# Running sums of a mixer block as prefix sums on GpSimd with eight tokens to a partition, and a new place for tile 0's one-hots

## What was changed

A sequence's 1024 tokens are laid out with eight tokens in a row to a partition, so a block holds four of each partition's eight, and two blocks make a sequence. The running sums are then additions along the tiles on GpSimd, in place, from the first tile of the sequence to the last; one small matmul for each sequence with a strictly triangular matrix gives every partition the sum of the partitions before it, and GpSimd adds that offset and multiplies the divisor with q's factor. The mixer has five stages instead of four, which begin in two of three slots; ten blocks of the first expert layer run ahead instead of eight. Gate and up are made with the features on the partitions (one matmul of 512 columns each), so that the transposes of h and their copies fall away. VectorE no longer makes the divisor from PSUM, and it builds tile 0's one-hots between tile 0's weighted one-hots and those of tiles 1 to 3. Some tiles share memory: half and quarter lie in vw, picked in pair, tail in x_t.

```diff
     NT = x.shape[0] // P
     NB = NT // TPB
-    x_dram = x.rearrange("(t p) d -> p t d", p=P)
-    out_dram = out.rearrange("(t p) d -> p t d", p=P)
+    TPS = 2 * TPB
+    x_dram = x.rearrange("(s p t) d -> p s t d", p=P, t=TPS)
+    out_dram = out.rearrange("(s p t) d -> p s t d", p=P, t=TPS)
...
-        picked = sb("picked", [P, 2, TPB * H, K])
-        wkv = sb("wkv", [P, 2, 2, TPB, P])
+        wkv = sb("wkv", [P, 4, 2, TPB, P])
...
-        q_exp = sb("q_exp", [P, 2, TPB, P])
-        prior = sb("prior", [P, 4, 2, P])
-        sum_kv = sb("sum_kv", [P, TPB * P])
-        y = sb("y", [P, TPB, P])
-        s_gate = sb("s_gate", [P, TPB, P])
+        q_exp = sb("q_exp", [P, 4, TPB, P])
+        offset = sb("offset", [P, 2, P])
+        s_gate = sb("s_gate", [P, TPB * P])
...
             dve.memset(carrier[:, carried[0] % 16:carried[0] % 16 + 1], 0.0)
-        AHEAD = NB // 2
+        AHEAD = 10
         SLOTS = 2 * NB
         order = [(0, m) for m in range(AHEAD)]
         for m in range(NB - AHEAD):
             order += [(1, m), (0, AHEAD + m)]
         order += [(1, m) for m in range(NB - AHEAD, NB)]
-        mix_slot = [min(2 * m + 1, m + AHEAD + 1) for m in range(NB)]
+        mix_slots = []
+        for m in range(NB):
+            begin = m + m // 2 + 1
+            divide = begin + 5 if m % 2 and m < NB - 1 else begin + 4
+            mix_slots += [[begin, begin + 1, begin + 2, divide, divide + 1]]
...
+        def dram_rows(dram, m):
+            return dram[:, m // 2, (m % 2) * TPB:(m % 2 + 1) * TPB, :]
...
+        def totalled(n):
+
+            return [m // 2 for m in mixed(n, 2) if m % 2]
...
+        def prefix_steps(m):
+
+            return 7 * (m // 2) + (7 if m % 2 else 3)
+
...
-            def running_sums(m):
-
-                odd = m % 2
-                pe.wait_ge(kv_d, m + 1)
-                pe.wait_ge(prior_d, 3 * m + 3)
-                for ch in range(2):
-                    o = empty("sums", m, ch)
-                    for t in range(TPB):
-                        tile_no = TPB * odd + t
-                        dst = o[:, t * P:(t + 1) * P]
-                        mm = pe.matmul(dst, tri[:], wkv[:, odd, ch, t, :], start=True, stop=tile_no == 0)
-                        if tile_no:
-                            before = wkv[:, odd, ch, 0, :] if tile_no == 1 else prior[:, PRIOR[tile_no - 2], ch, :]
-                            mm = pe.matmul(dst, ones[:], before, start=False, stop=True)
-                    mm.then_inc(sum_mm, 1)
+            def sequence_offset(seq):
+
+                pe.wait_ge(prefix_d, 7 * seq + 7)
+                o = empty("off", seq)
+                pe.matmul(o[:, 0:2 * P].rearrange("p (c d) -> p c d", c=2), tri[:], wkv[:, (2 * seq + 1) % 4, :, TPB - 1, :],
+                          start=True, stop=True).then_inc(off_mm, 1)
             def turn_y(m):
-                pe.wait_ge(y_d, 3 * m + 3)
-                flip(empty("yt", m), y).then_inc(yt_mm, 1)
+                pe.wait_ge(y_d, 2 * m + 2)
+                flip(empty("yt", m), wkv[:, m % 4, 0]).then_inc(yt_mm, 1)
             def gate_and_up(m):
                 pe.wait_ge(yt_out, m + 1)
                 for kind, w in (("g", 1), ("u", 0)):
-                    o = empty(kind, m)
-                    for t in range(TPB):
-                        tok = slice(t * P, (t + 1) * P)
-                        mm = pe.matmul(o[:, tok], flipped[:, tok], w_sw[:, w * P:(w + 1) * P], start=True, stop=True)
-                    mm.then_inc(uv_mm, 1)
-
-            def turn_h(m):
+                    pe.matmul(empty(kind, m), w_sw[:, w * P:(w + 1) * P], flipped[:], start=True,
+                              stop=True).then_inc(uv_mm, 1)
+
+            def mix_out(m):
                 pe.wait_ge(h_d, m + 1)
-                flip(empty("ht", m), s_gate).then_inc(ht_mm, 1)
-
-            def mix_out(m):
-                pe.wait_ge(ht_out, m + 1)
                 o = empty("o", m)
                 for t in range(TPB):
                     tok = slice(t * P, (t + 1) * P)
-                    mm = pe.matmul(o[:, tok], flipped[:, tok], w_o[:], start=True, stop=True)
+                    mm = pe.matmul(o[:, tok], s_gate[:, tok], w_o[:], start=True, stop=True)
                 mm.then_inc(o_mm, 1)
             def sims(n, t, odd):
...
             def body(n, cur, nxt, second, odd):
-                for m in mixed(n, 3):
+                for m in mixed(n, 4):
                     turn_y(m)
                 if nxt:
                     sims(n + 1, 2, 1 - odd)
                 if cur:
                     experts_down(n, 1, odd)
-                for m in mixed(n, 3):
+                for m in mixed(n, 4):
                     gate_and_up(m)
                 if cur:
...
                     gates(n, 1)
                     experts_up(n, 0, odd)
                     experts_down(n, 2, odd)
-                for m in mixed(n, 3):
-                    turn_h(m)
...
                 if cur:
                     gates(n, 3)
-                for m in mixed(n, 3):
+                for m in mixed(n, 4):
                     mix_out(m)
-                for m in mixed(n, 2):
-                    running_sums(m)
+                for seq in totalled(n):
+                    sequence_offset(seq)
                 if cur:
                     experts_up(n, 2, odd)
                 for m in mixed(n, 0):
...
             def take_turned(m, odd):
                 act.wait_ge(xt_d, m + 1)
                 act.copy(xs[:, odd, 0, :], bank("turn", m)).then_inc(xcp_d, 1)
-                wait(act, xlo_d, m)
+                wait(act, res_d, m - 2)
                 act.copy(x_t[:], bank("turn", m)).then_inc(xcp_d, 1)
             def take_residual(n):
                 act.wait_ge(up_mm, 4 * n + 4)
-                wait(act, res_d, n)
-                act.activation(flat(tail), flat(acc[:]), ACT.Copy, scale=0.5).then_inc(acc_out, 1)
+                act.wait_ge(xlo_d, min(n + 3, SLOTS))
+                act.activation(tail[:], flat(acc[:]), ACT.Copy, scale=0.5).then_inc(acc_out, 1)
...
-            def take_sum(m):
-                act.wait_ge(sum_mm, 2 * m + 2)
-                wait(act, y_d, 3 * m)
-                act.copy(sum_kv[:], bank("sums", m, 1)).then_inc(sum_out, 1)
+                act.activation(flat(q_exp[:, buf]), flat(q_exp[:, buf]), ACT.Copy, bias=1.0).then_inc(eq_d, 1)
+
+            def take_offset(seq):
+                act.wait_ge(off_mm, seq + 1)
+                wait(act, share_d, 6 * seq)
+                o = bank("off", seq)
+                act.activation(offset[:, 0, :], o[:, 0:P], ACT.Copy, bias=CUM_EPS).then_inc(off_out, 1)
+                act.copy(offset[:, 1, :], o[:, P:2 * P]).then_inc(off_out, 1)
             def take_y(m):
                 act.wait_ge(yt_mm, m + 1)
-                act.wait_ge(qkv_mm, 3 * mixed_by(mix_slot[m] + 2, 0))
-                wait(act, o_mm, m)
+                act.wait_ge(qkv_mm, 3 * mixed_by(mix_slots[m][4] - 1, 0))
+                wait(act, uv_mm, 2 * m)
                 act.copy(flipped[:], bank("yt", m)).then_inc(yt_out, 1)
             def take_gate(m):
                 act.wait_ge(uv_mm, 2 * m + 1)
-                wait(act, ht_mm, m)
-                act.activation(flat(s_gate), bank("g", m), ACT.Silu).then_inc(silu_d, 1)
-
-            def take_h(m):
...
             pool.memset(mhalf[:], -0.5).then_inc(pconst, 1)
             pool.memset(ones[:], 1.0).then_inc(pconst, 1)
             pool.wait_ge(pconst, 2)
-            pool.affine_select(out=tri[:], in_=ones[:], compare_op=ALU.is_ge, fill=0.0, base=0,
+            pool.affine_select(out=tri[:], in_=ones[:], compare_op=ALU.is_ge, fill=0.0, base=-1,
                                pattern=[[1, P]], channel_multiplier=-1).then_inc(pconst, 1)
             pool.affine_select(out=ident[:], in_=ones[:], compare_op=ALU.is_equal, fill=0.0, base=0,
...
             def weigh_values(m):
-                odd = m % 2
+                buf = m % 4
                 pool.wait_ge(ek_d, 4 * m + 4)
                 pool.wait_ge(qkv_out, 3 * m + 3)
-                pool.tensor_tensor(wkv[:, odd, 1], wkv[:, odd, 1], wkv[:, odd, 0], ALU.mult).then_inc(kv_d, 1)
+                pool.tensor_tensor(wkv[:, buf, 1], wkv[:, buf, 1], wkv[:, buf, 0], ALU.mult).then_inc(kv_d, 1)
+
+            def prefixes(m):
+
+                buf = m % 4
                 pool.wait_ge(kv_d, m + 1)
-                wait(pool, sum_mm, 2 * m)
-                first = TPB - 1 if odd else 0
-                for t in range(first, first + 3):
-                    wait(pool, prior_d, 3 * m + t - first)
-                    pool.tensor_tensor(prior[:, PRIOR[t]], prior[:, PRIOR[t - 1]] if t else wkv[:, odd, :, 0, :],
-                                       wkv[:, odd, :, t - first + 1 - odd, :], ALU.add).then_inc(prior_d, 1)
+                done = prefix_steps(m - 1) if m else 0
+                for t in range(0 if m % 2 else 1, TPB):
```

(134 more changed lines are left out.)

32 lines of the change are left out of this document (13 added, 19 removed).

## The program it belongs to

```python
def _L0_attn_ref(x, w_qkv, w_swiglu, w_out):
    qkv = jnp.einsum('btd,ed->bte', rms_norm(x), w_qkv)
    q, k, v = jnp.split(qkv, 3, axis=-1)
    q = rms_norm(q)
    k = rms_norm(k)
    w = jnp.exp(k)
    kv = w * v
    w = jnp.cumsum(w, axis=1)
    kv = jnp.cumsum(kv, axis=1)
    y = kv / (w + 1e-06)
    y = jax.nn.sigmoid(q) * y
    uv = jnp.einsum('bte,fe->btf', y, w_swiglu)
    u, g = jnp.split(uv, 2, axis=-1)
    return x + jnp.einsum('btd,ed->bte', u * jax.nn.silu(g), w_out)
...
x = x + 0.5 * _L0_ffn_ref(_layernorm(x, axis=-1), ...)
x = x + _L0_attn_ref(_layernorm(x, axis=-1), L0_attn_w_qkv, L0_attn_w_swiglu, L0_attn_w_out)
x = x + 0.5 * _L0_ffn_ref(_layernorm(x, axis=-1), ...)
```

## Baseline

| | |
|---|---|
| median of the runs | 1629.46 us |
| profiled execution, own time | 1627.54 us |
| its span | 1625.8 us |
| PE (TensorE matmul) busy | 1551.1 us (95%) |
| DVE (VectorE) busy | 1557.3 us (96%) |
| ACT (ScalarE) busy | 1056.3 us (65%) |
| POOL (GpSimd) busy | 424.2 us (26%) |
| chain that ended last, share of the span | PE 55%, DVE 30%, issue 6%, ACT 3%, DMA 3% |
| mean granted clock of TensorE | 0.989 |

### Profiler output for the unedited kernel

One profiled execution on the slowest core, in us unless ns is written; L12 is line 12 of the kernel. 1 busy time (PEld: TensorE's weight loads), 2 busy tenths in 40 slices (PEclk: granted clock), 3 DMA queues, 4 the chain that ended last, 5 costly groups with the idle time before them and its releaser, 6 DMA issues.

```text
span 1625.8 us, 54606 instructions
## 1 busy us (share of the span) xinstructions
PE 1551.1 (95%) x21680; PEld 1400.6 (86%) x21680; DVE 1557.3 (96%) x6012; ACT 1056.3 (65%) x2852; POOL 424.2 (26%) x335
## 2 busy tenths in 40 slices
PE   2999999999999999999999999999999999999997
PEld 1788899888988988889888989889988998888987
DVE  5999999999999999999999999999999999999994
ACT  4467676666756666666675877778777855555631
POOL 4111222322123231232312234322432233111101
PEclk8999999999999999999999999999999999999999
DMA  6111101111101111001111011110111011111011
GB/s 181 28 28 28 28 2 28 28 28 28 28 3 35 28 35 28 22 15 28 35 28 34 8 22 35 28 34 2 28 35 28 8 28 34 34 35 34 14 26 37
DMA packets 34095, 48.60 MB, mean 30 GB/s; under 512 B 4528, under 2 KB 14896, under 8 KB 33712
## 3 DMA queue, kind: packets, MB, share of 16 engines
q1 hardware_dynamic: 33840, 45.11, 12.0%
HBM read 7.34 MB, written 4.19 MB: 7 GB/s over the span
## 4 chain that ended last, share of the span: by engine, by line
PE 55%; DVE 30%; issue 6%; ACT 3%; DMA 3%; SPq 2%; POOL 1%; POOLq 0%; DVEq 0%; ACTq 0%
PE acc L528 16%; PE gate L517 9%; DVE sg L1125 5%; PE stream L493 4%; PE stream L494 4%; PE stream L495 4%; DVE idx_y L980 3%; DVE hot_b L1115 3%; PE stream L431 3%; DMA vbd<-vw 2%; DVE cand_x L962 2%; DVE top_y L967 2%; DVE pos L1006 2%; DVE idx_x L976 2%; PE acc L532 2%
## 5 line engine op out<-in xcount | busy, mean ns | idle before, releaser
L528 PE MATMUL acc<-upw,sg 128*128 128x128 f32 x4096 | 485.8, 277 | 0.0
L528 PEld LDWEIGHTS acc<-upw,sg 128*128 128x128 f32 x4096 | 470.6, 193 | 2.2
L612 ACT ACTIVATE sg<-stream 128x512 f32<-128x512 f32 x512 | 305.6, 597 | 213.3 <-PE stream L495 186.4
L493 PE MATMUL stream<-xs,down 128*128 128x128 f16 x2048 | 351.2, 220 | 7.6 <-DVE x_all L1152 6.0
L494 PE MATMUL stream<-xs,down 128*128 128x128 f16 x2048 | 351.0, 219 | 0.0
L495 PE MATMUL stream<-xs,down 128*128 128x128 f16 x2048 | 351.0, 219 | 0.0
L1125 DVE TENSOR_TENSOR sg<-sg,gate 128x1024 f32<-128x1024 f32 x256 | 305.2, 1208 | 30.9 <-PE gate L517 30.9
L517 PEld LDWEIGHTS gate<-vbd,hot_b 128*128 128x128 f16 x8192 | 258.3, 99 | 45.1 <-DMA vbd<-vw 38.2
L517 PE MATMUL gate<-vbd,hot_b 128*128 128x64 f16 x8192 | 266.3, 194 | 30.5 <-DMA vbd<-vw 21.7
L1115 DVE TENSOR_TENSOR hot_b<-iota_b,b 128x4096 f16<-128x4096 f16 x128 | 292.4, 2304 | 0.0
L915 POOL TENSOR_TENSOR x_all<-x_all,tail 128x512 f32<-128x512 f32 x32 | 40.6, 1270 | 788.1 <-DVE hot_b L1115 759.6
(11 more groups left out here) (146 smaller groups left out, 2798.6 us busy)
## 6 DMA issues: line engine op xcount, KB each, us to landing
vbd<-vw SPq DMA_DIRECT2D x128, 192.0 KB, 3.8
vbd<-vw SPq DMA_DIRECT2D x128, 64.0 KB, 2.0
out<-x_all SPq DMA_DIRECT2D x16, 256.0 KB, 2.9
sg<-down_t SPq DMA_DIRECT2D x1, 1024.0 KB, 7.7
x_all<-x SPq DMA_DIRECT2D x1, 512.0 KB, 4.1
sg<-w_gu_t SPq DMA_DIRECT2D x1, 256.0 KB, 5.4
w_qkv<-w_qkv_t SPq DMA_DIRECT2D x1, 192.0 KB, 3.7
sg<-w_queries SPq DMA_DIRECT2D x1, 128.0 KB, 4.0
```

The source lines that it names most:

```text
L493: pe.matmul(o, down[:, 0, e], xs[:, odd, 0, tok], start=True, stop=False)
L528: pe.matmul(acc[:, t, :], sg[:, t % 2, a, :], upw[:, a, :], start=(a == 0), stop=False)
L612: act.activation(sg[:, t % 2, 4 * j:4 * j + 4, :].rearrange("p a t -> p (a t)"), bank(f"down {t}", m, j), ACT.Silu).then_inc(dn_out, 1)
```

## Forecast, written ahead of the run

VectorE was taken to bound most stages, TensorE only where a mixer block runs in every slot. 1629.5 - 10.9 (divisor) - 18 (idling) = 1600.6 us; forecast 1601, 1587 to 1619 for 8 in 10, faster 0.88.

## Measured

Run time stayed within half a per cent, up by 0.46%.

The changed kernel takes 1635.12 us (median of six runs, 1633.3 to 1637.4) against 1628.22 for the kernel before: a ratio of 1.0046, 95% interval 1.0033 to 1.0059. It is slower by half a per cent, where the forecast had it 1.7% faster.

What follows compares the result with a forecast made beforehand.

Steps and rivals of the forecast that it cites:

- TensorE's load goes, so VectorE's idling goes: Between start and end, where VectorE idles 29.9 us: with TensorE no longer filling any slot, about 18 us should go.
- VectorE loses 10.9 us: On VectorE only the divisor goes, 10.9 us; reciprocal, product, gate and residual stay.
- 61 us more on an engine that is busy 26%: GpSimd gets three passes per block, each about 1274 ns, so about 61 us more on an engine busy 26%.
- 85 us off TensorE: Running sums: triangular and all-ones matmuls go, 47.6 + 37.1 us in two rows; eight small offset matmuls come.
- The one-hots' new place costs nothing by itself: Tile 0's one-hots moved: no VectorE cost; tile 0's gate operand earlier, transfers of tiles 1 to 3 2.3 us later.
- The strongest way to the other side: GpSimd passes precede normalisation; late rows and transfers stall TensorE, then VectorE, over 1 us in 32 slots: near 1640; slower 0.08.

## Afterwards

### Why the prediction was wrong

The change took much work off TensorE, little off VectorE, and gave GpSimd more. The forecast was 1601 us; measured were 1635.12, a ratio of 1.0046 (1.0033 to 1.0059).

**The main cause: the work taken off TensorE was not what VectorE waited for (its waits for TensorE at the slots' beginnings were 21.1 us before and 20.2 after), and what VectorE itself saved (9.6 us) was given back as waiting for GpSimd (11.3 us).** The forecast had VectorE at 10.9 us less work and 18 us less idling; in the profiled spans it came to 2.6 us more of the one and 7.3 more of the other. What came on top of the idling lies in waits for ScalarE's copies (6.1 us more in two places) and in the last slot (2.7 us more for the gates), while other waits fell a little; what made these two longer was not tried.

**"TensorE's load goes, so VectorE's idling goes": wrong, the largest miss.** The forecast saw TensorE busy 100 of 100 us in a stretch where VectorE idled 2.94 us, and concluded that any work off TensorE would free that idling. With only the all-ones matmuls of the running sums left out of the kernel before, TensorE was busy 19.6 us less and the time fell from 1627.29 to 1626.69 us only. VectorE waits for TensorE at one place of the slot, its first gate product: 21.1 us in all before and 20.2 after, outside the last slot. What decides that wait is the TensorE work between the point where TensorE last waits for VectorE (for the mixer's residual, which frees a PSUM bank) and tile 0's gates. The projections, the transposes of y and the gate and up matmuls lie in that stretch, and the change kept them; the running sums lie ahead of it. In the kernel after, TensorE waits up to 1.6 us at that bank, where before it waited up to 1.0; and in the slots from 1050 to 1350 us, which TensorE filled before, it waits 0.3 us there once the all-ones matmuls are left out. With the gate and up matmuls of the changed kernel moved behind tile 0's gates, and nothing more taken off TensorE, VectorE's wait for the gates fell from 32.7 to 20.7 us and the time from 1635.12 to 1624.92 us.

**What the forecast left out: TensorE's clock.** Four of the 16 waits at the slots' beginnings took 2.4 to 2.5 us after the change, the others 0.8 to 1.3, and ahead of each of the four TensorE had run for a stretch at 1.2 GHz. At 0.8 us they would have cost about 6.6 us less (an estimate from these waits). The kernel before has no such stretch between 114 and 1550 us. So a part of what the lighter TensorE saved went back through its clock; no run changes the clock alone. It is not the main cause: the run with gate and up moved had a clock as low, and was 10.2 us faster.

**"VectorE loses 10.9 us": right as a removal, but not as a sum.** The divisor (10.9 us in its row) took 9.6 us without its overlap with the next instruction, and it went. But VectorE's sums of pairs and some one-hots became longer wherever a GpSimd pass was under way: a sum of pairs 1.39 us instead of 0.42, one of the one-hots 2.77 instead of 2.27. That adds 14.6 us instead of 3.3, so 11.3 us came for 9.6 saved. With GpSimd's three passes (the two additions of the offset and the product with q's factor) made on a quarter of the data, VectorE's busy time was 9.1 us shorter and the kernel took 1629.66 us instead of 1635.12. The Trainium skill, in "SBUF — State Buffer", section "Who interferes with whom", says that a VectorE instruction with two SBUF inputs contends with a GpSimd instruction that reads SBUF, and that one with at most one SBUF input, outside the two-port modes, does not; the trace agrees for these two: the sums of pairs, with both inputs in SBUF, are held up, and the gate product, whose gates lie in PSUM, took 1206 ns in the mean after and 1208 before.

**"61 us more on an engine that is busy 26%": a third too little, and the wrong thing to look at.** GpSimd's three passes took 80.7 us:

```profile
L905 POOL TENSOR_TENSOR wkv<-wkv,offset 128x512 f32<-128x512 f32 x16 | 37.8, 2363 | 0.0
...
L910 POOL TENSOR_TENSOR wkv<-wkv,offset 128x512 f32<-128x512 f32 x16 | 22.4, 1402 | 0.0
L909 POOL TENSOR_TENSOR wkv<-wkv,q_exp 128x512 f32<-128x512 f32 x16 | 20.5, 1279 | 1.3
```

Two of the rows stand near the 1274 ns that the forecast assumed. In L905 half the passes wait for a one-hot of VectorE: one that began at 1014.61, 0.06 us ahead of a one-hot of 2.27 us, is recorded with 3.46 us. GpSimd's low share said nothing on what its passes would do to VectorE; their place did. Moved behind the sums of pairs, they brought the time to 1628.87 us, though they then held up other instructions, 11.4 us in all.

**"85 us off TensorE": too large.** The two rows of the running sums' matmuls, 47.6 and 37.1 us, are unions of each line alone, and matmuls of the two lines take turns and overlap. The chain of the kernel before has one block's whole running sums in 3.6 us (from 1064.81 to 1068.39), so the 16 blocks take at most about 57 us. TensorE's busy time fell by 33 us, less again, since matmuls that the change left alone took longer in all: those with the experts' upward weights 489.0 us instead of 485.8, one of the three rows of those downward 358.2 instead of 351.2, the gates 276.5 instead of 266.3. These 20 us fit the 50 us more at 1.2 GHz, half of which is 25 (an estimate).

**"The one-hots' new place costs nothing by itself": not so in general, and no main cause here.** Undone in the changed kernel, it leaves 1632.59 us, with an interval (1.0024 to 1.0051) that overlaps that of the whole change. Made alone in the kernel before, it costs 1.3%: TensorE waits for the later transfers and comes late to the next slot's gates, and VectorE waits 40.8 us for gates instead of 30.9. About 8 us of that cost, which only unprofiled executions have, go with a mean clock of 0.983 to 0.984 instead of 0.990, and why it was lower there is unexplained. So is why the place matters so much less in the changed kernel.

**The strongest way to the other side** had late normalised rows and later transfers stall TensorE, near 1640 us. The time was close to it, the way was not. TensorE's waits for normalised rows lie in the start alone (12.6 us in one wait, before and after). The later transfers did stall TensorE, 42.2 us instead of 21.7, but that did not reach VectorE at the slots' beginnings (20.2 us instead of 21.1); whether it is what lengthened the last slot's wait is open.

Open: the effects of the single runs (9 to 10 us for the order of gate and up, 5.5 for GpSimd's passes, 2.5 or less for the one-hots' place) were not measured together, and the cost of the new distribution of the mixer's stages over the slots was not tried by itself. In two early slots TensorE waits 2.8 and 3.2 us for ScalarE's copy of the projections' input; the longest such wait of the kernel before is 1.2 us.

### What to carry to other kernels

When two engines are both over 95% busy, work taken off one need not help: here what counted lay between that engine's last wait for the other and what the other waits for next. Find that stretch first, by the slot, and then move or remove what lies in it. Look too at whether TensorE, with less to do, still holds its clock in that stretch. Before work is given to GpSimd, look at which VectorE instructions will run beside it: here those with both inputs in SBUF waited for a running GpSimd pass over a whole tile. It does not hold for every GpSimd instruction: five sums of pairs that began beside a power of 128x8 elements, 1.6 us long, took their usual 0.42 us. Nor is it only those with two inputs: in the run with GpSimd's passes made on a quarter of the data, a copy of 16-bit index words took 1.03 us instead of 0.29 and ended 0.14 us after the GpSimd pass beside it. Busy times of two lines whose matmuls take turns must not be added; read a stretch of the chain instead.

### What was not expected of the hardware

A hold-up counts as busy time: the record of a held instruction spans the wait (1.39 us for 0.42 us of work), so the busy share of VectorE rose to 99.06 of 100 us from 1100 to 1200 while it waited. It works both ways: a GpSimd addition of 128x256 elements that takes 0.73 us alone took 2.66 beside a one-hot.

With less work TensorE was at the lower of its two clock levels for longer: its mean granted clock was 0.974 after and 0.989 before, which is 84 us and 34 us at 1.2 GHz. In the kernel after, from 100 us on, each fall of the clock but that at the very end came during waits of TensorE of 1.9 to 5.1 us in all, or within 1.4 us behind them, for transfers, for ScalarE's copies or for VectorE. Not every such wait was followed by one: the 2.9 us for a transfer that ended at 108.89 us was not.
